# GpSimd gathers of a two-layer graph network, in groups of four with a wait for landed rows

## The chip, the cores and the metric

The kernel runs on one core of one Trainium2 chip. A core has five engines that run their own instruction streams: TensorE (matrix multiplies, PE in the rows), VectorE (DVE), ScalarE (ACT), GpSimd (POOL) and SyncE (SP), and 16 DMA engines that all of them use. The streams meet at semaphores. A DMA adds 16 to its semaphore when all of it has landed. The metric is the time of one execution in microseconds (us) on the device.

## The reference

Two graph networks run over the same graph of 12,500 nodes and 412,500 edges, sorted by their target node.

```python
# L0: two graph convolutions
deg = segment_sum(ew, dst);  dis = where(deg > 0, rsqrt(deg), 0)
conv(x, W, b) = segment_sum((x @ W.T)[src] * (dis[src] * ew * dis[dst])[:, None], dst) + b
x = layernorm(x + conv(relu(conv(x, W1, b1)), W2, b2))
# L1: encoder, two message steps, decoder; ln and mlp(silu) as usual, width 64
n = ln(mlp(x));  e = ln(mlp(edge_attr_8))
for s in range(2):
    e = e + ln(mlp(concat([e, n[src], n[dst]])))
    agg = segment_sum(e, dst)
    n = n + ln(mlp(concat([n, agg])))
x = layernorm(x + mlp(n))
```

What matters here is that a value of the source node, `x[src]` or `n[src]`, is needed for every edge, four times over in the program. The source nodes of neighbouring edges are random.

## The kernel before

**Tiles and passes.** The edges are cut into tiles of 128, one edge to a partition, and a turn handles eight tiles (G = 8). 403 turns cover all edges. Four edge passes run one after the other, each through `edge_loop`: g1 (first convolution, with the edge encoder beside it; rows of 16 floats from `xs_d`), g2 (second convolution; rows of 16 floats from `ys_d`), s0 and s1 (the two message steps; rows of 64 floats from `ta_d`). Between them stand short stages that sum over nodes and run the node networks. The names of the tiles begin with g_ in g1 and g2, and with s_ in s0 and s1.

**A turn.** GpSimd issues eight indirect DMAs (L720). Each fetches the source rows of one tile's 128 edges from DRAM into one of eight buffers `gt`, and adds 16 to that buffer's semaphore `s_g`, so 128 stand for a complete turn. In g1 and g2 VectorE multiplies the rows by the edge weights (L749). In s0 and s1 TensorE transposes the rows (L842), adds the target's part (L848) and the edge's own (L851), and ScalarE and VectorE work on through the network and its normalisation. At the end TensorE sums the edges of one node by a product with a one-hot matrix (L863), and the result goes to DRAM.

**What sets the order.** Each engine has its own stream, written out in `sp`, `pool`, `dve`, `act` and `pe` within `edge_loop`, with the stages of a turn shifted against one another by L_GA, L_PRE, L_LN and so on. `drive` (L569) writes out the first 11 turns, a hardware loop whose body is eight turns, and the last ones. Engines wait through two helpers: `done` waits for a count of another engine's finished turns, and `landed` for a count of landed DMAs. `settle` puts an increment of a semaphore that nobody reads behind a wait; the wait is carried by that instruction. GpSimd's waits before a turn's gathers are for the index tile `ix` (loaded by SyncE, one load for four turns), and for the reader of the buffer eight turns ago (`done` on `p_pre` or `v_msg`).

**The lines that count.** `pool` L708 to L723 issues the gathers. The first reader of a turn's rows is L748/L749 (`landed`, then the product) in the g passes and L839/L842 in the s passes. SyncE's `indices` L683 to L689 waits with `landed` for the turns that read an index buffer before it refills it. Outside the passes GpSimd also gathers with the same kind of instruction: L931 fetches 26 tiles of 128 rows for the node sums, and L944 fetches 98 more behind a wait for two accumulating DMAs (L940).

Of the kernel before, what the change touches and what calls it, by code (L numbers as in the profile page):

```python
# [13 lines left out]
G = 8  # L14
# [41 lines left out]
def build(nc, a, out):  # L56
    ctx = ExitStack()
    with ctx:
# [5 lines left out]
        def mark(name):  # L64
            return Mark(ctx.enter_context(nc.semaphore(name)))
# [503 lines left out]
        def drive(eng, step, tail):  # L569

            for j in range(11):
                step(j, j // 8, j % 8)
            with eng.Fori(1, (NIST - 3) // 8) as i:
                for b in range(3, 11):
                    step(i * 8 + b, i, b)
            for j in range(NIST, NIST + tail):
                step(j, j // 8, j % 8)
# [5 lines left out]
        def stage(j, off):  # L583

            return not isinstance(j, int) or 0 <= j - off < NIST

        def done(eng, sem, j, off):

            v = j - (off - 1)
            if not isinstance(v, int) or v > 0:  # L590
                eng.wait_ge(sem.sem, v + sem.base)

        def landed(eng, sems, n, i, b, off):

            d = len(sems)
            gen = i * (8 // d) + (b - off) // d
            if not isinstance(gen, int) or gen >= 0:
                m = sems[(b - off) % d]
                eng.wait_ge(m.sem, (gen + 1) * (16 * n) + m.base)

        def settle(eng, sem):

            eng.sem_inc(sem, 1)
# [3 lines left out]
        def onehot(eng, P, columns, j):  # L607
# [11 lines left out]
        s_m = [ctx.enter_context(nc.semaphore(f"e_mark{b}")) for b in range(2)]  # L619
        s_ix, s_g, s_z, s_so, s_ro, s_dl = [[mark(f"e_{n}{b}") for b in range(m)]  # L620
                                            for n, m in (("ix", 2), ("g", 8), ("z", 8), ("so", 2), ("ro", 2), ("dl", 2))]

        def edge_loop(tag, FG, table, seg_d, mlp=None, attr=False, expand=False, zsrc=None, zw=None, zout=None, ew2=None):


            L_GA = 2 if expand else 3
# [4 lines left out]
            with ExitStack() as c:  # L631
# [50 lines left out]
                def sp(eng):  # L682
# [22 lines left out]
                            windows(eng, mybir.EngineType.SP, j, b, 0)  # L705
                    drive(eng, step, L_BW if expand or attr else 0)

                def pool(eng):  # L708
                    def step(j, i, b):
                        if stage(j, L_GA):  # L710
                            k, r, h = (b - L_GA) % 8, (b - L_GA) % 4, (b - L_GA) // 4 % 2
                            if r == 0 or isinstance(j, int):
                                eng.wait_ge(s_ix[h].sem, (i + (b - L_GA) // 8 + 1) * 16 + s_ix[h].base)
                            if expand:
                                done(eng, p_pre, j, L_GA + 8)
                            if ew2 is not None:
                                done(eng, v_msg, j, L_GA + 8)
                            settle(eng, s_m[1])
                            for s in range(G):
                                eng.indirect_dma_start(out=gt[k][:, s, :], out_offset=None, in_=table[:, :],  # L720
                                                       in_offset=bass.IndirectOffsetOnAxis(ap=ix[h][:, r * G + s:r * G + s + 1], axis=0),
                                                       ).then_inc(s_g[k].sem, 16)
                    drive(eng, step, L_GA)  # L723
# [100 lines left out]
                def pe(eng):  # L824
# [53 lines left out]
                    drive(eng, step, L_SEG)  # L878

                in_block(nc, {"sync": sp, "gpsimd": pool, "vector": dve, "scalar": act, "tensor": pe})  # L880
                for m in (v_p, p_seg, a_seg):
                    m.passed(NIST)
# [147 lines left out]
        def norm16(eng, x, t1, st):  # L1030
# [14 lines left out]
            return eng.tensor_tensor(x[:, :, :], x[:, :, :], b16(st[2]), ALU.mult)  # L1045

        edge_loop("g1", 16, xs_d, seg80_d, mlp=(e_w1[0], e_b1[0]), attr=True, zout=z_d, ew2=ew)

        def conv1():
# [73 lines left out]

        conv1()
        edge_loop("g2", 16, ys_d, seg16_d, ew2=ew)

        def conv2():
# [220 lines left out]
        cg.close()  # L1348
        node_phase("ne", 16, lambda i: xf[:, i, :], n_w0, n_b0[0], 0, False, nxt=0)
        edge_loop("s0", 64, ta_d, seg64_d, mlp=(e_w1[1], e_b1[1]), expand=True, zsrc=z_d, zw=zw[0], zout=e_d)  # L1350
        node_phase("n0", 128, lambda i: NA[:, i, :], nb_w0[0], n_b0[1], 1, True, nxt=1, edges=1)
        edge_loop("s1", 64, ta_d, seg64_d, mlp=(e_w1[2], e_b1[2]), expand=True, zsrc=e_d, zw=zw[1])
# [51 lines left out]
```

## Time and profile before

| | us |
|---|---|
| median of 3 runs | 18,428.46 (18,419.24 to 18,450.14) |
| profiled execution | 18,413.29 |
| its span, first to last instruction | 18,411.5 |
| GpSimd busy | 13,008.4 (71%) |
| TensorE busy | 10,919.2 (59%) |
| VectorE busy | 7,873.8 (43%) |
| ScalarE busy | 3,029.6 (16%) |

The busy times are sums over the whole program, and the engines run side by side. A row of the groups of instructions gives a line, an engine, an operation, what it writes and reads, how often it ran, its total and mean time, and then the idle time of that engine just before it with what ended that idle time. "Issue" means that nothing the profile shows was waited for. A DMA that GpSimd issues shows on GpSimd for as long as it works on it; the rows land later, and that is not part of its time. PEclk is the granted clock of TensorE as a share of the full 2.4 GHz; 0.5 is the level of 1.2 GHz.

### The profile page before, as it was taken

What the parts mean: (1) busy time and instruction counts of PE and PEld (TensorE: products, weight loads), DVE (VectorE), ACT (ScalarE), POOL (GpSimd) and SP (SyncE); (2) the same over time, 40 slices, a digit from 0 to 9 for tenths busy, and PEclk for the clock granted to TensorE, in tenths of its full rate; (3) what the DMA queues carried; (4) which work ended last, traced back from release to release, by engine and by line L of the source; (5) the groups of instructions that cost most, each with busy time, mean ns of one, the idle gap of its engine ahead of it and who ended that gap; (6) DMA issues with size and microseconds to landing.
All of it is one profiled execution on the core that took longest, in us unless ns stands there. A gap on an engine that the chain in (4) does not pass through costs nothing. (4 is left out here: it accounts for less than half of the span.)

```text
span 18411.5 us, 256036 instructions
## 1 busy us (share of the span) xinstructions
PE 10919.2 (59%) x61970; PEld 8697.4 (47%) x61970; DVE 7873.8 (43%) x22504; ACT 3029.6 (16%) x5247; POOL 13008.4 (71%) x13518
## 2 busy tenths in 40 slices
PE   0566666665233333333387777777766777776767
PEld 0454545554233333333255555555545555555555
DVE  2544444444111111111145655655555555555543
ACT  0233333332000000000021111111121111111111
POOL 2677777777677777777547777777757777777772
PEclk9766666666555555555568888888877877878875
DMA  1222222222111111111135555555534555545440
GB/s 59 62 70 68 70 68 70 68 69 69 21 14 14 14 14 14 14 13 14 12 101 156 156 155 156 155 154 154 157 79 130 131 129 132 129 129 133 129 119 13
DMA packets 2031268, 1570.78 MB, mean 85 GB/s; under 512 B 1340117, under 2 KB 1497177, under 8 KB 2029449
## 3 DMA queue, kind: packets, MB, share of 16 engines
q10 hardware_dynamic: 932082, 898.84, 15.1%
q0 software_dynamic: 446304, 295.04, 11.2%
q1 hardware_dynamic: 652511, 373.44, 7.4%
q14 instruction: 319, 2.61, 0.1%
q8 instruction: 52, 0.85, 0.0%
HBM read 961.50 MB, written 604.22 MB: 85 GB/s over the span
## 5 line engine op out<-in xcount | busy, mean ns | idle before, releaser
L720 POOL DMA_INDIRECT s_gt<-ta_d,s_ix x6448 | 6216.2, 964 | 2331.4 <-issue 1944.4
L863 PE MATMUL psw<-g_R,g_P 128*128 128x80 f32 (+1 forms) x12896 | 2607.2, 365 | 2931.2 <-DVE g_R L749 2612.7
L863 PEld LDWEIGHTS psw<-g_R,g_P 128*128 128x128 f32 x12896 | 2504.1, 298 | 3373.7 <-issue 3373.7
L720 POOL DMA_INDIRECT g_gt<-ys_d,g_ix x3224 | 3055.6, 948 | 1042.6 <-issue 983.0
L720 POOL DMA_INDIRECT g_gt<-xs_d,g_ix x3224 | 3053.1, 947 | 1020.6 <-issue 982.2
L749 DVE TENSOR_TENSOR g_R<-g_gt,ew 128x128 f32<-128x128 f32 x806 | 250.8, 311 | 4567.0 <-DMA g_gt<-ys_d,g_ix 3440.3
L863 PEld LDWEIGHTS psw<-s_R,s_P 128*128 128x128 f32 x12896 | 1772.0, 211 | 628.0 <-issue 621.6
L842 PE MATMUL ps<-ident,s_gt 128*128 128x128 f32 x3224 | 689.7, 352 | 2090.8 <-DMA s_gt<-ta_d,s_ix 2090.1
L863 PE MATMUL psw<-s_R,s_P 128*128 128x64 f32 x12896 | 1675.2, 288 | 13.3 <-DVE s_R L762 8.4
L842 PEld LDWEIGHTS ps<-ident,s_gt 128*128 128x128 f32 x3224 | 446.2, 175 | 2324.2 <-issue 1423.4
L848 PE MATMUL ps<-s_Pt,s_Bw 128*64 128x128 f32 x12896 | 1345.3, 376 | 0.0
L851 PE MATMUL ps<-s_z,zw 128*128 128x512 f32 x1612 | 1324.2, 915 | 0.0
L851 PE MATMUL ps<-g_z,e_w 16*128 16x512 f32 x806 | 548.2, 766 | 1247.4 <-DMA g_z<-in_attr_t 1247.4
L793 ACT ACTIVATE g_sg<-psw 128x640 f32<-128x640 f32 (+1 forms) x806 | 395.7, 491 | 4676.3 <-PE psw L863 4676.3
L608 DVE TENSOR_TENSOR g_P<-ps,dlT 128x1024 f32<-128x1024 f32 x806 | 983.2, 1220 | 396.9 <-PE psw L863 386.9
L848 PEld LDWEIGHTS ps<-s_Pt,s_Bw 128*64 128x64 f32 x12896 | 1057.5, 192 | 199.9 <-issue 199.9
L608 DVE TENSOR_TENSOR s_P<-psw,dlT 128x1024 f32<-128x1024 f32 x806 | 981.5, 1218 | 212.1 <-PE psw L863 211.2
L779 ACT ACTIVATE s_sq<-ps 128x512 f32<-128x512 f32 x806 | 481.5, 597 | 2876.1 <-issue 1884.5
L788 ACT ACTIVATE s_hT<-ps 128x512 f32<-128x512 f32 x806 | 480.9, 597 | 2811.7 <-PE ps L851 2797.2
L831 PE MATMUL ps<-e_w,s_hT 128*128 128x128 f32 x6448 | 931.7, 290 | 2.8 <-ACT s_hT L788 2.8
L754 DVE TENSOR_REDUCE s_ss<-s_sq 128x8 f32<-128x512 f32 x806 | 547.9, 680 | 866.8 <-ACT s_sq L779 813.4
L734 DVE SCALAR_TENSOR_TENSOR s_rT<-ps,gct,s_z 128x512 f32<-128x512 f32 x403 | 302.4, 750 | 1268.4 <-DMA e_d<-s_rT 1260.2
(289 smaller groups left out, 13190.5 us busy)
## 6 DMA issues: line engine op xcount, KB each, us to landing
s_dl<-dl_d SPq DMA_DIRECT2D x404, 512.0 KB
seg_d<-s_sg ACTq DMA_DIRECT2D x806, 256.0 KB
seg_d<-g_sg ACTq DMA_DIRECT2D x403, 320.0 KB
z_d<-g_rT ACTq DMA_DIRECT2D x403, 256.0 KB
s_z<-z_d ACTq DMA_DIRECT2D x403, 256.0 KB
s_Bw<-tb_d ACTq DMA_DIRECT2D x3224, 32.0 KB
s_Bw<-tb_d SPq DMA_DIRECT2D x3224, 32.0 KB
s_gt<-ta_d,s_ix POOLq DMA_INDIRECT x6448
```

The lines of the kernel that those rows point to most:

```text
L608: return eng.tensor_tensor(P[:, :, :], bc(columns.rearrange("p (o e) -> p o e", o=1), [128, G, 128]), bc(dlT[:, bass.ds(j * G, G)].rearran ...
L720: eng.indirect_dma_start(out=gt[k][:, s, :], out_offset=None, in_=table[:, :], in_offset=bass.IndirectOffsetOnAxis(ap=ix[h][:, r * G + s:r ...
L734: eng.scalar_tensor_tensor(out=rT[k][:, :], in0=ps[5][:, :], scalar=gct[1][:, 0:1], in1=zt[kz][:, :], op0=ALU.mult, op1=ALU.add).then_inc( ...
L754: eng.reduce_sum(ss[:, :], sq[k][:, :, :], axis=AX.X)
L779: eng.activation(sq[k][:, :, :].rearrange("p s f -> p (s f)"), ps[2 + k][:, :], ACT.Square).then_inc(a_sq.sem, 1)
L788: eng.activation(hT[k][:, :], ps[k][:, :], ACT.Silu).then_inc(a_h.sem, 1)
L793: eng.activation(sg[k][:, :].rearrange("p (t f) -> p t f", t=G), psw[:, 0:G * SP_].rearrange("p (t f) -> p t f", t=G)[:, :, 0:FS], ACT.Cop ...
L831: eng.matmul(ps[2 + k][:, 128 * q:128 * q + 128], hT[k][:, 128 * q:128 * q + 128], mlp[0][:, :], start=q == 0, stop=False, skip_group_chec ...
L842: eng.matmul(ps[k][:, 128 * q:128 * q + 128], rows[:, 128 * q:128 * q + 128], ident[:, :], start=q == 0, stop=False, is_transpose=True, sk ...
L848: eng.matmul(ps[k][half:half + 64, 128 * q:128 * q + 128], Bw[(b - L_PRE) % 4][:, t, :], Pt[k][:, 128 * t:128 * t + 128], start=False, sto ...
L851: eng.matmul(ps[k][:, :], (e_w0 if attr else zw)[:, :], zt[(b - L_PRE) % DZ][:, :], start=not expand, stop=True, skip_group_check=True).th ...
L863: last = eng.matmul(psw[:, SP_ * t:SP_ * t + FS], P[k][:, s, :], R[k][:, s, :], start=True, stop=True)
```

## The change

GpSimd issues a turn's gathers in two groups of four. Before the first group it now waits until all eight gathers of the previous turn have landed (`landed` with the offset L_GA + 1). Before the second group it waits until the first group has landed: the new `half_landed` waits on the same buffer's semaphore for 64 counts (four gathers of 16) into this generation, a generation being 128 counts, since a buffer comes around every eighth turn. Both waits are followed by `settle`. The gathers themselves, their number, their buffers and every other engine's stream are the same. Since `pool` serves all four passes, all four change.

```diff
+                def half_landed(eng, i, b, k):
+
+                    eng.wait_ge(s_g[k].sem, (i + (b - L_GA) // 8) * (16 * G) + (8 * G + s_g[k].base))
+                    settle(eng, s_m[1])
+
                 def pool(eng):
                     def step(j, i, b):
                         if stage(j, L_GA):
...
                             if ew2 is not None:
                                 done(eng, v_msg, j, L_GA + 8)
+                            landed(eng, s_g, G, i, b, L_GA + 1)
                             settle(eng, s_m[1])
                             for s in range(G):
+                                if s == G // 2:
+                                    half_landed(eng, i, b, k)
                                 eng.indirect_dma_start(out=gt[k][:, s, :], out_offset=None, in_=table[:, :],
```

GpSimd's stream before, at the start of the loop body in g1: two turns, eight gathers each. `e_vmsg` is VectorE's count of finished turns, `e_ix0` the index tile.

```order
L591 ISA [waits e_ix0]
L720 DMA g_gt<-xs_d,g_ix 128x16 [waits e_vmsg]
L720 DMA g_gt<-xs_d,g_ix 128x16 x7
L591 REGISTER_ALU
L720 DMA g_gt<-xs_d,g_ix 128x16 [waits e_vmsg]
L720 DMA g_gt<-xs_d,g_ix 128x16 x7
```

The same two turns in the changed kernel; `e_g7` and `e_g0` are the semaphores of the gathered rows in buffers 7 and 0, and `x3` stands for three more gathers.

```order
L591 ISA [waits e_ix0]
L599 REGISTER_ALU [waits e_vmsg]
L728 DMA g_gt<-xs_d,g_ix 128x16 [waits e_g7]
L728 DMA g_gt<-xs_d,g_ix 128x16 x3
L710 REGISTER_ALU
L728 DMA g_gt<-xs_d,g_ix 128x16 [waits e_g0]
L728 DMA g_gt<-xs_d,g_ix 128x16 x3
L591 REGISTER_ALU
L599 REGISTER_ALU [waits e_vmsg]
L728 DMA g_gt<-xs_d,g_ix 128x16 [waits e_g0]
L728 DMA g_gt<-xs_d,g_ix 128x16 x3
```

Nothing has moved: the gathers stand in the same order, and a wait for gathered rows stands before every fourth. The first wait of a turn is for the buffer of the turn before, the second for the turn's own. (The view leaves the semaphore increments of `settle` out and shows their waits at the next gather.)

## Rows read from the trace of the kernel before

**Rows 1.** Costliest groups of instructions: gathers, and who waits for their rows.

```profile
L720 POOL DMA_INDIRECT s_gt<-ta_d,s_ix x6448 | 6216.2, 964 | 2331.4 <-issue 1944.4
L842 PE MATMUL ps<-ident,s_gt 128*128 128x128 f32 x3224 | 689.7, 352 | 2090.8 <-DMA s_gt<-ta_d,s_ix 2090.1
...
L720 POOL DMA_INDIRECT g_gt<-ys_d,g_ix x3224 | 3055.6, 948 | 1042.6 <-issue 983.0
L720 POOL DMA_INDIRECT g_gt<-xs_d,g_ix x3224 | 3053.1, 947 | 1020.6 <-issue 982.2
L749 DVE TENSOR_TENSOR g_R<-g_gt,ew 128x128 f32<-128x128 f32 x806 | 250.8, 311 | 4567.0 <-DMA g_gt<-ys_d,g_ix 3440.3
```

**Rows 2.** Windows of passes g1, g2, s0, s1: engines' busy us (count), PEclk, DMA share, GB/s.

```profile
504.80:4540.30 4035.50, 2567.68 (x12467) 2043.11 (x12467) 1969.06 (x6432) 1256.04 (x2010) 3053.10 (x3224) 0.69 0.27 69
4861.30:8900.00 4038.70, 1434.75 (x6432) 1402.02 (x6432) 591.54 (x804) 111.59 (x402) 3055.59 (x3224) 0.50 0.12 14
9389.60:13486.50 4096.90, 3114.06 (x20462) 2396.89 (x20462) 2425.44 (x6809) 715.74 (x1204) 3113.81 (x3224) 0.81 0.57 155
13810.80:17896.00 4085.20, 2905.11 (x18860) 2227.92 (x18861) 2185.45 (x6419) 710.77 (x1203) 3102.40 (x3224) 0.80 0.50 130
```

**Rows 3.** Waits of GpSimd: what for, us in total, times, longest.

```profile
POOL s_gt L720 <- issue: 1944.4, 6378, 0.3
POOL s_gt L720 <- DMA s_ix<-in_src_s: 366.3, 2, 282.7
...
POOL s_gt L720 <- PE ps L851: 20.7, 68, 0.3
```

**Rows 4.** Windows, gathers of L720 alone: from a pass's start, busy us (count).

```profile
504.80:3018.30 2513.50, 1901.64 (x2008) 0.69 0.26 69
9389.60:13007.00 3617.40, 2749.38 (x2848) 0.81 0.57 155
13810.80:15917.00 2106.20, 1599.21 (x1664) 0.79 0.50 130
```

**Rows 5.** Timeline in g1: start, us, engine, line, [idle before, releaser].

```profile
3017.18 0.94 POOL L720 DMA_INDIRECT g_gt<-xs_d,g_ix  x1 [0.30 <-issue]
...
3019.58 0.29 DVE L749 TENSOR_TENSOR g_R<-g_gt,ew 128x128 f32<-128x128 f32 x1 [4.23 <-DMA g_gt<-xs_d,g_ix]
```

**Rows 6.** Timeline in s0 and s1: three eighth gathers and the matmuls behind them.

```profile
13006.76 0.94 POOL L720 DMA_INDIRECT s_gt<-ta_d,s_ix  x1 [0.30 <-issue]
...
13009.84 0.66 PE L842 MATMUL ps<-ident,s_gt 128*128 128x128 f32 x4 [2.13 <-DMA s_gt<-ta_d,s_ix]
...
15916.77 1.03 POOL L720 DMA_INDIRECT s_gt<-ta_d,s_ix  x1 [0.30 <-issue]
...
15919.94 0.90 PE L842 MATMUL ps<-ident,s_gt 128*128 128x128 f32 x3 [2.98 <-DMA s_gt<-ta_d,s_ix]
...
15927.18 0.94 POOL L720 DMA_INDIRECT s_gt<-ta_d,s_ix  x1 [0.30 <-issue]
...
15932.32 0.69 PE L842 MATMUL ps<-ident,s_gt 128*128 128x128 f32 x2 [5.18 <-DMA s_gt<-ta_d,s_ix]
```

**Rows 7.** Chain that ended last, from the node sums after s1: start, us, what.

```profile
17918.71 0.02 POOLq L32
17918.73 0.77 issue
17919.50 0.94 POOL n_ns_L L931
...
17950.69 2.31 DMA n_ns_L<-seg_d,lidx
17953.00 0.04 issue
...
18008.71 0.27 issue
```

**Rows 8.** Windows in s0 at a low and a high clock, columns as in rows 2.

```profile
9410.00:9437.00 27.00, 23.21 (x104) 16.76 (x105) 14.03 (x45) 3.17 (x6) 20.56 (x22) 0.51 0.35 85
10470.00:10500.00 30.00, 21.06 (x165) 16.71 (x165) 19.73 (x54) 5.38 (x9) 22.96 (x24) 0.90 0.54 144
```

## The prediction

> **What bounds the kernel now.** I read the list of costliest groups first. Its top three rows are the gathers of the edge passes on GpSimd: 12,896 of them at 0.95 to 0.96 us each, and ahead of nearly every one GpSimd is idle with "issue" as the cause, 1,944.4 us over 6,378 of the s gathers, 0.30 us each [rows 1]. Second, the busy time by stage, one window for each edge pass [rows 2]: the four passes take 4,035.5, 4,038.7, 4,096.9 and 4,085.2 us, and each holds 3,224 gathers, so one gather leaves every 1.25 to 1.27 us in all four, whatever else the pass does. The passes differ widely in their other work (TensorE is busy for 1,435 us in g2 and 3,114 us in s0), yet their lengths agree within 1.5%. That is the sign of a common limit, and the only thing they share in equal number is the gathers. Third, the waits of GpSimd: its two starts of an s pass apart, all it ever waits for in them is 20.7 us for TensorE, a place where the 0.30 us between gathers is merely named otherwise [rows 3]. The other engines, by contrast, wait for gathered rows: VectorE's L749 for 4,567.0 us, TensorE's L842 for 2,090.8 us [rows 1]. So GpSimd sets the pace: 8 gathers, 10.0 us a turn in the g passes and 10.15 us in the s passes. Anything that lengthens GpSimd's turn lengthens the program, 403 times in each of four passes.
>
> Today GpSimd never waits for a gather to land. It generates the next one while the rows of the last are on their way, so the landing time is wholly hidden.
>
> **The change, part by part.** No gather, load or computation is added or taken away. GpSimd gets two waits a turn: before the first gather for all eight gathers of the turn before, before the fifth for the first four of its own turn. That is 403 waits in the middle of turns and 402 between turns, 805 a pass, 3,220 in all. Behind the waiting instruction stand only gathers on GpSimd's queue, and behind these, through the rows, VectorE (g passes) and TensorE (s passes). SyncE's loads of indices wait for landed rows as before and have a longer turn to do it in, so they cost nothing; if that cover went, GpSimd would wait for the indices too, as it does at a pass's start [rows 3].
>
> A wait costs the time from the start of the group's fourth gather until its rows are there (A), and from there to the start of the next gather (B), less the 1.25 us after which that gather would have started anyway.
>
> A, in the g passes: 2,008 gathers, which is 251 turns of eight, start before 3018.30 [rows 4], so the gather at 3017.18 is the eighth of its turn. VectorE's L749, which waited 4.23 us for exactly these rows, starts at 3019.58 [rows 5]: 2.40 us. Two rows of the chain at the program's end say the same of a gather of 256-byte rows in a quiet stretch: 2.31 us from its start to its landing, and 0.04 us more until TensorE starts [rows 7]. I take 2.38 us. The bounds are 2.31 us and the 3.1 us of the s rows below.
>
> A, in the s passes: the counts 2,848 and 1,664 (356 and 208 turns) make the gathers at 13006.76 and 15916.77 the eighth of theirs [rows 4]; TensorE's L842 starts 3.08 and 3.17 us later, and in a bad turn, 15927.18 to 15932.32, 5.14 us later [rows 6]. These are eighth gathers. For the fourth no row shows a waiter, so it lies between the quiet 2.31 us and these. Their DMA engines are busy for 57% and 50% of the pass, against 27% and 12% in g [rows 2], and a turn that is longer by two fifths spreads the same bytes over more time (57% becomes about 40%). I take 2.70 us as the mean over both kinds of wait, near the middle of 2.31 and 3.17; the bounds are 2.31 and 3.17 us.
>
> B: the code puts the wait on a semaphore instruction of its own (`settle`), and the gather comes behind it. The chain shows such a place: GpSimd's queue instruction at 17918.71 takes 0.02 us, then come 0.77 us of issue, then the first gather at 17919.50 [rows 7]. So 0.79 us. The other bound is a gather that carries its wait itself: 0.27 us from the landing at 18008.71 to the gather [rows 7]. I take 0.79 us, because the form of the instructions is the one that the change writes. In running turns that delay is hidden since the sequencer is ahead of the gathers; a wait that ends late exposes it.
>
> The sum: g, 2.38 + 0.79 - 1.25 = 1.92 us for each of 1,610 waits, 3,091 us. s, 2.70 + 0.79 - 1.25 = 2.24 us for 1,610 waits, 3,606 us. Together 6,697 us. The profiled execution took 18,413.3 us (its span is 18,411.5), which gives 25,110 us; the median of the runs shown is 15 us above the profiled one, so I predict 25,125 us.
>
> What the rest does meanwhile: a turn becomes 13.8 us in g and 14.6 us in s. In s, TensorE's work has to fit into that even if its clock falls, as it well may when TensorE is idle for more of the time. In s0 the stretch 9410 to 9437 ran at 0.51 of full clock (the 1.2 GHz level) with 104 matmuls, 2.04 turns at the 50.8 recorded matmuls that a turn has (20,462 over 403), so 11.4 us busy and 13.2 us elapsed for a turn [rows 2, 8]. At 0.90 it is 30 us for 165 matmuls, 9.2 us a turn. 13.2 is below 14.6, so TensorE stays covered at either level, by a margin of 1.4 us, and costs nothing in the sum. Outside the passes nothing changes.
>
> **The rivals.**
>
> 1. Calmer queues. In the traces landing takes longer where the DMA engines are busier (2.40 us at a share of 0.27, about 3.1 us at 0.50 to 0.57) [rows 2, 4 to 6]. If the longer turn takes all of that away, s lands in 2.40 us too: 1,610 x 1.94 = 3,123 us in place of 3,606, so 24,640 us. Against it: the bytes of a turn still come in bursts right behind the rows that landed. The Trainium skill, DMA: Bandwidth & Descriptors, section "Latency and other measured facts", says that lighter HBM load makes the fixed part of a DMA smaller; by that rule the outcome is this rival's, and the two kinds of pass above lean the same way.
>
> 2. The quick restart. If the next gather starts 0.27 us after the landing, because GpSimd's queue has it decoded while it waits, each wait is 0.52 us cheaper: 3,220 x 0.52 = 1,674 us less, 23,450 us. For it: the row at 18008.71. Against it: there the wait sits on the gather, and here on an instruction ahead of it.
>
> 3. Crowded s passes. The waits end at a fixed point of the turn, and the stores and loads that landed rows release may fall on the next group each time. With 3.17 us instead of 2.70 that is 1,610 x 0.47 = 757 us more, 25,880 us. TensorE at 1.2 GHz with a turn of 15.5 us, if its elapsed 13.2 us grew by the longer waits, would give about the same (806 x 0.9 = 725 us).
>
> 4. Not slower. One mechanism could do it: gathers that leave an emptied queue follow each other faster, since the 0.30 us between them might be the price of those still under way. It would need a group of four to take 5.0 us with its wait, so the steps between four gathers could take only 5.0 - 2.38 - 0.79 = 1.83 us, 0.61 us each. The engine alone is busy 0.94 us with one [rows 5, 7], so it breaks even nowhere; even with the 0.30 us gone entirely, 9,660 steps x 0.30 = 2,898 us come off and 22,230 us remain. It could otherwise come about only if the waits were satisfied when reached. The thresholds are 64 and 128 counts into a turn's generation, 16 a gather, so they name the gathers just issued, and I give this little.
>
> **How the numbers follow.** Forecast 0.67; calmer queues 0.12; quick restart 0.07; crowded s passes 0.13; not slower 0.01. The likeliest is 25,125 us. The ends of all unknowns together would be 22,700 us (2.31 and 0.27 us everywhere: 3,220 x 1.33 = 4,283) and 27,150 us (3.17 and 0.79 everywhere: 3,220 x 2.71 = 8,726). The range of 24,300 to 25,950 us holds the forecast, calmer queues and crowded s passes; it leaves out the quick restart and the tails of the rest. The cheapest case that I give weight to is still thousands of us above the 0.2% (37 us) that a measurement of this kernel can tell from no change, so slower has 0.99 and faster and same share the rest.
>
> **What the changed profile would show.** Right: idle time ahead of GpSimd's gathers in two of eight, released by a DMA of the gathered tile: A + B less the gather's own 0.94 us, 2.23 us in g and 2.55 us in s; six of eight still 0.30 us apart; pass lengths near 5,580 us (g) and 5,890 us (s); GpSimd's busy time unchanged near 13,008 us while its share falls to 52%. Calmer queues: s passes as long as g passes plus the 50 us that they differ now. Quick restart: gathers that start 0.3 us after landing and passes about 420 us shorter than I say. Crowded: s passes above 6,200 us. Gathers closer than 1.25 us within a group would speak for the fourth rival. I would be wrong outright if the idle ahead of the gathers stayed at 0.30 us throughout, or if TensorE or VectorE no longer waited for gathered rows in the s passes.

## The result, and the profile after

The changed kernel takes 24,823.69 us (median of 8 runs, 24,798.81 to 24,862.75), the one before 18,430.99 us in the same comparison (8 runs, 18,409.26 to 18,450.14). The ratio is 1.3469 with a 95% interval of 1.3454 to 1.3484. The forecast was 25,125 us: the kernel is slower as predicted, inside the range, and 301 us less slow than the likeliest case. The profiled execution took 24,844.34 us, its span 24,842.6 us.

The groups of instructions on GpSimd show where the time went. The columns are those of [rows 1].

```profile
L728 POOL DMA_INDIRECT s_gt<-ta_d,s_ix x6448 | 6150.7, 954 | 5746.3 <-issue 2957.4 <-DMA s_gt<-ta_d,s_ix 2410.3 <-DMA s_ix<-in_src_s 378.6
L728 POOL DMA_INDIRECT g_gt<-ys_d,g_ix x3224 | 3040.3, 943 | 2587.9 <-issue 1306.5 <-DMA g_gt<-ys_d,g_ix 1214.9 <-DMA g_ix<-in_src_s 59.8
L728 POOL DMA_INDIRECT g_gt<-xs_d,g_ix x3224 | 3040.1, 943 | 2584.7 <-issue 1430.5 <-DMA g_gt<-xs_d,g_ix 1109.0 <-DMA g_ix<-in_src_s 38.4
```

The counts are the same, and the busy times even a little lower. All that grew is the idle time ahead of the gathers. In g it was 1,042.6 + 1,020.6 us [rows 1] and is 2,587.9 + 2,584.7: 3,109 us more. In s it was 2,331.4 and is 5,746.3: 3,415 us more. The gathers themselves are 28 us (g) and 66 us (s) shorter. The net of 6,430 us is the whole difference of the two spans, 6,431 us, so the rest of the program adds nothing to it.

The windows of the four passes, with the columns of [rows 2] (span, TensorE, its weight loads, VectorE, ScalarE, GpSimd, granted clock, DMA share, GB/s):

```profile
504.40:6090.80 5586.40, 2753.47 (x12473) 2224.32 (x12473) 2014.34 (x6432) 1264.40 (x2012) 3040.10 (x3224) 0.63 0.19 50
6412.30:11980.70 5568.40, 1434.74 (x6432) 1402.11 (x6432) 587.29 (x804) 111.36 (x402) 3040.30 (x3224) 0.50 0.08 10
12468.10:18183.80 5715.70, 3300.52 (x20462) 2565.76 (x20462) 2413.03 (x6821) 718.82 (x1204) 3050.09 (x3224) 0.72 0.41 111
18524.00:24326.80 5802.80, 3155.72 (x18862) 2398.63 (x18862) 2207.11 (x6431) 718.90 (x1204) 3100.55 (x3224) 0.73 0.35 92
```

The g passes are where they were forecast (5,580 us). The s passes came out at 5,716 and 5,803 us instead of 5,890. TensorE's clock in them fell from 0.81 and 0.80 to 0.72 and 0.73, while its work in s0, 3,300 us, still fits easily into 5,716 us.

Two waits seen from close by. The timeline of g2 (start, us, engine, line, in brackets the idle before and its releaser); the first gather shown is the fifth of its turn:

```profile
9002.09 0.94 POOL L728 DMA_INDIRECT g_gt<-ys_d,g_ix  x1 [2.13 <-DMA g_gt<-ys_d,g_ix]
9003.34 0.94 POOL L728 DMA_INDIRECT g_gt<-ys_d,g_ix  x1 [0.30 <-issue]
9004.59 0.95 POOL L728 DMA_INDIRECT g_gt<-ys_d,g_ix  x1 [0.30 <-issue]
9005.84 0.94 POOL L728 DMA_INDIRECT g_gt<-ys_d,g_ix  x1 [0.30 <-issue]
9008.30 0.29 DVE L757 TENSOR_TENSOR g_R<-g_gt,ew 128x128 f32<-128x128 f32 x1 [12.22 <-DMA g_gt<-ys_d,g_ix]
9008.96 0.94 POOL L728 DMA_INDIRECT g_gt<-ys_d,g_ix  x1 [2.17 <-DMA g_gt<-ys_d,g_ix]
```

Three steps of 1.25 us, then one of 3.12 us: the rows of the gather at 9005.84 reach VectorE 2.46 us after it starts, and GpSimd's next gather comes 0.66 us after VectorE has begun. VectorE had been idle for 12.22 us.

The same place in s0, with TensorE as the reader:

```profile
15009.30 0.94 POOL L728 DMA_INDIRECT s_gt<-ta_d,s_ix  x1 [0.30 <-issue]
15011.94 1.09 PE L850 MATMUL ps<-ident,s_gt 128*128 128x128 f32 x4 [6.07 <-DMA s_gt<-ta_d,s_ix]
15012.57 0.95 POOL L728 DMA_INDIRECT s_gt<-ta_d,s_ix  x1 [2.32 <-issue]
```

Here the step is 3.27 us. The releaser is named "issue" although it is the same wait: the 2.32 us of idle, not the name of the releaser, identifies a waited gather. TensorE and VectorE still wait for rows at every turn, as the list of costliest groups says:

```profile
L850 PE MATMUL ps<-ident,s_gt 128*128 128x128 f32 x3224 | 885.0, 430 | 5077.2 <-DMA s_gt<-ta_d,s_ix 5077.2
...
L757 DVE TENSOR_TENSOR g_R<-g_gt,ew 128x128 f32<-128x128 f32 x806 | 235.9, 293 | 7794.6 <-DMA g_gt<-ys_d,g_ix 4973.4
```

TensorE waited 2,090.8 us for gathered rows before [rows 1] and waits 5,077.2 us now.

One thing had not been foreseen. Once in every body of the hardware loop, that is once in eight turns and always in the same one of the eight, the second gather of a turn does not follow at 1.25 us. The timeline of g1:

```profile
3360.22 0.94 POOL L728 DMA_INDIRECT g_gt<-xs_d,g_ix  x1 [2.17 <-issue]
3362.28 0.94 POOL L728 DMA_INDIRECT g_gt<-xs_d,g_ix  x1 [1.11 <-issue]
3363.52 0.95 POOL L728 DMA_INDIRECT g_gt<-xs_d,g_ix  x1 [0.30 <-issue]
```

The step is 2.06 us, 0.81 us too long. With 49 bodies a pass and four passes this is about 158 us in all.

### The profile page after: what moved, and what is told of

It is laid out like the page before. It is cut to its first block and busy times, and to the rows that moved or that the text cites. A ratio compares the mean times of both kernels' runs of the same rounds, so it can differ in the third digit from the quotient of the medians.

```text
span 24842.6 us, 258542 instructions
## 1 busy us (share of the span) xinstructions
PE 11554.2 (47%) x61970; PEld 9228.5 (37%) x61970; DVE 7916.3 (32%) x22504; ACT 3046.7 (12%) x5247; POOL 12913.5 (52%) x13518
## 5 line engine op out<-in xcount | busy, mean ns | idle before, releaser
L728 POOL DMA_INDIRECT s_gt<-ta_d,s_ix x6448 | 6150.7, 954 | 5746.3 <-issue 2957.4
L871 PE MATMUL psw<-g_R,g_P 128*128 128x80 f32 (+1 forms) x12896 | 2700.4, 375 | 5089.7 <-DVE g_R L757 4142.7
L871 PEld LDWEIGHTS psw<-g_R,g_P 128*128 128x128 f32 x12896 | 2592.9, 307 | 5532.9 <-issue 5510.2
L728 POOL DMA_INDIRECT g_gt<-ys_d,g_ix x3224 | 3040.3, 943 | 2587.9 <-issue 1306.5
L728 POOL DMA_INDIRECT g_gt<-xs_d,g_ix x3224 | 3040.1, 943 | 2584.7 <-issue 1430.5
L850 PE MATMUL ps<-ident,s_gt 128*128 128x128 f32 x3224 | 885.0, 430 | 5077.2 <-DMA s_gt<-ta_d,s_ix 5077.2
L850 PEld LDWEIGHTS ps<-ident,s_gt 128*128 128x128 f32 x3224 | 576.8, 217 | 5308.3 <-issue 3333.3
L856 PE MATMUL ps<-s_Pt,s_Bw 128*64 128x128 f32 x12896 | 1592.8, 428 | 0.0
L856 PEld LDWEIGHTS ps<-s_Pt,s_Bw 128*64 128x64 f32 x12896 | 1270.0, 224 | 266.5 <-issue 229.5
L749 DVE TENSOR_SCALAR s_Pt<-s_dl,iop 128x1024 f32<-128x1024 bf16 x806 | 621.1, 771 | 1447.4 <-PE ps L859 1434.7
L859 PEld LDWEIGHTS ps<-g_z,e_w 16*128 16x128 f32 x806 | 182.0, 240 | 2034.4 <-DMA g_z<-in_attr_t 1982.5
```

Source lines behind the costliest of these rows:

```text
L749: eng.tensor_scalar(Pt[t % 2][:, :], dl[h][:, t % 2 * G * 128:(t % 2 + 1) * G * 128], iop[:, 0:1], None, ALU.is_equal).then_inc(v_pt.sem, 1)
L850: eng.matmul(ps[k][:, 128 * q:128 * q + 128], rows[:, 128 * q:128 * q + 128], ident[:, :], start=q == 0, stop=False, is_transpose=True, sk ...
L856: eng.matmul(ps[k][half:half + 64, 128 * q:128 * q + 128], Bw[(b - L_PRE) % 4][:, t, :], Pt[k][:, 128 * t:128 * t + 128], start=False, sto ...
L859: eng.matmul(ps[k][:, :], (e_w0 if attr else zw)[:, :], zt[(b - L_PRE) % DZ][:, :], start=not expand, stop=True, skip_group_check=True).th ...
L871: last = eng.matmul(psw[:, SP_ * t:SP_ * t + FS], P[k][:, s, :], R[k][:, s, :], start=True, stop=True)
```

## The experiments

The theory that they test is the one on record: each wait costs landing (A) plus restart (B) less the hidden 1.25 us, and nothing else. Where one run was made its time has no interval; the kernel before took 18,386 to 18,454 us in all the runs that stood beside these experiments.

The experiments ran on several chips, and landing is not quite the same on all. Pass g2 shows it, with edits that leave its traffic alone. The eighth gather of a turn lands there in a mean of 2.27 to 2.28 us in the four kernels on chip 14 (one wait a turn, four waits, older rows, drain). It takes 2.33 us in the four on chip 4 (the quick restart, more load, the paced kernel, the first version of L741). In the three on chip 8 it takes 2.35 us, as in the kernel before and in the changed one (2.35 us each). Each chip was used in one session only, so chip and session can't be told apart here. For a kernel of 3,220 waits 0.02 us is 64 us, and 0.08 us is 258 us. The kernel before, which hides its landing, shows nothing of it: its medians beside the experiments are 18,412 to 18,432 us.

**One wait a turn, and four.** The first kernel leaves out the wait in the middle of a turn (1,608 waits are left), the second waits after every two gathers (6,444).

```diff
 # one wait a turn
-                                if s == G // 2:
-                                    half_landed(eng, i, b, k)
 # four waits a turn
+                                if s and s % 2 == 0:
+                                    part_landed(eng, i, b, k, s)   # 16 * s counts into the generation
```

> Only the wait between turns is kept (one per turn, 402 a pass), the one in the middle of a turn is left out. Theory (each wait adds landing + restart - 1.25 us, independent of the others): in the changed kernel 3,220 waits cost 6,431 us of span, 2.00 us each, so 1,608 waits cost about 3,215 us: 21,640 us. Rival (eight gathers in a row load the queues more than four, so the eighth lands late again in the s passes, 3.1 us as before): 806 x 0.55 us more, 22,080 us. Rival (the cost is that of groups as such and not of the count of waits): near 24,800 us.

> Four waits a turn, one ahead of every second gather, 6,444 in all. Theory: 6,444 x 2.00 us = 12,890 us, 31,300 us; in the s passes a little less, since the queues are calmer still: 31,000 us. Rival (part of a wait's cost is a fixed toll of the turn and not of the wait): clearly below 30,000 us.

Measured: 22,011.76 us with one, 31,380.34 us with four. Over the profiled execution of before that is 2.24 us a wait (3,598.5 / 1,608) and 2.01 us (12,967 / 6,444), against 2.00 us in the changed kernel (6,431 / 3,220). Cost per wait is thus nearly constant from two to four waits a turn, as the theory says; with the changed kernel's landing in g2 (2.35 us for 2.27) the four-wait kernel would come to some 2.09 us, an estimate. With one wait it is 0.24 us higher, nearer to the rival's 22,080 us than to the forecast's 21,640. The rows that are waited for land in a mean of 2.66 us over the four passes there, where the changed kernel has 2.47 us: 0.19 us. The late second gather of each loop body is spread over half as many waits: 0.05 us more. The rival put all of it on the s passes, and that is only partly so, as the groups of the one-wait kernel show:

```profile
L726 POOL DMA_INDIRECT s_gt<-ta_d,s_ix x6448 | 6198.2, 961 | 4284.3 <-issue 3149.6 <-DMA s_gt<-ta_d,s_ix 746.6 <-DMA s_ix<-in_src_s 345.7
L726 POOL DMA_INDIRECT g_gt<-xs_d,g_ix x3224 | 3041.4, 943 | 1950.4 <-issue 1586.4 <-DMA g_gt<-xs_d,g_ix 318.5 <-DMA g_ix<-in_src_s 38.2
...
L726 POOL DMA_INDIRECT g_gt<-ys_d,g_ix x3224 | 3041.2, 943 | 1802.0 <-issue 1349.2 <-DMA g_gt<-ys_d,g_ix 386.5 <-DMA g_ix<-in_src_s 59.7
```

g1 (`xs_d`) has 148 us more idle than g2 (`ys_d`), while in the changed kernel the two differ by 3 us. Landing in g1 thus changes with the kernel too (2.70 us here, 2.35 us there), and not in the s passes alone.

**The same number of waits, for older rows.** Before the first gather the wait is for the turn before last, so that two groups of four have been issued since. Before the fifth it is for the turn before, one group ago.

```diff
-                            landed(eng, s_g, G, i, b, L_GA + 1)
+                            landed(eng, s_g, G, i, b, L_GA + 2)
...
                                 if s == G // 2:
-                                    half_landed(eng, i, b, k)
+                                    landed(eng, s_g, G, i, b, L_GA + 1)
+                                    settle(eng, s_m[1])
```

> As many waits as in the changed kernel, but each for rows issued a group or more earlier: before the first gather the turn before last, before the fifth the turn just before. Landing (2.4 us) plus restart (0.77 us) is 3.2 us, shorter than a group of four (5.0 us). Theory (only exposed landing costs): no difference from the kernel before, ratio 0.998 to 1.002. Rival (a wait costs its restart of 0.77 us even when what it waits for lands while gathers are still queued): 1,612 x 0.77 = 1,240 us more, ratio 1.067. Rival (the instructions of the waits cost by themselves, 0.1 us each): ratio 1.017.

Measured: 18,433.93 us (median of 10 runs), ratio to before 1.0001 (0.9991 to 1.001). The number of waits and of settling instructions is that of the changed kernel, and they cost nothing that can be measured. GpSimd's waits in this kernel (total, times, longest):

```profile
POOL s_gt L725 <- issue: 1878.4, 6158, 0.6
...
POOL g_gt L725 <- DMA g_gt<-ys_d,g_ix: 122.5, 402, 0.3
```

402 gathers of g2 now name the gathered tile as their releaser, yet none waits more than 0.3 us: the row is a wait that was satisfied in time and lies inside the usual gap. This is the plainest evidence of the study: waiting for rows is free as long as one more group is on its way, and 6,400 us dear when none is.

**A drain in place of the waits.** GpSimd's `drain` before the first and the fifth gather, no semaphore wait for rows.

```diff
                             settle(eng, s_m[1])
+                            eng.drain()
                             for s in range(G):
+                                if s == G // 2:
+                                    eng.drain()
```

> No wait for landed rows: GpSimd drains at the same two places, so that the next gather is handed over only when the fourth one is done on the engine. This leaves the restart and takes the landing away. Theory (restart is about 0.77 us from the moment that releases GpSimd's queue): step of 0.94 + 0.77 = 1.71 us in place of 1.25, 3,224 x 0.46 = 1,480 us more, 19,910 us. Rival (restart is short where the engine has only just stopped): within 200 us of 18,430 us. Rival (a drain includes the landing): near 24,800 us.

Measured: 24,833.32 us, the changed kernel again, and not the 19,910 us of an empty engine. The timeline of g1 and the group of g2:

```profile
3002.42 0.94 POOL L724 DMA_INDIRECT g_gt<-xs_d,g_ix  x1 [0.31 <-issue]
...
3005.54 0.94 POOL L724 DMA_INDIRECT g_gt<-xs_d,g_ix  x1 [2.17 <-issue]
```

```profile
L724 POOL DMA_INDIRECT g_gt<-ys_d,g_ix x3224 | 3040.9, 943 | 2596.9 <-issue 2537.1 <-DMA g_ix<-in_src_s 59.8
```

The step is 3.12 us. By the semaphore events of the trace the next gather starts 0.90 to 0.94 us after the rows have landed, in every one of the 3,220 places, and the `drain` itself ends 0.20 us after the landing. A drain on GpSimd thus lasts here until its indirect DMAs have landed. The expectation for it was wrong, and its rival right. That the total comes within 10 us of the changed kernel is partly luck: the restart is 0.13 us longer, the rows land 0.07 us sooner on this chip, and the late second gather does not occur.

**The restart.** In the turns that are written out ahead of and behind the loop, the settling instruction goes ahead of the wait, so that the gather carries the wait itself.

```diff
+                            if isinstance(j, int):
+                                settle(eng, s_m[1])
+                                landed(eng, s_g, G, i, b, L_GA + 1)
...
+                                    half_landed(eng, i, b, k, isinstance(j, int))   # without settle in these turns
```

> The changed kernel, but in the turns that are written out (the first 11 steps and the last ones of each pass, outside the hardware loop) the two waits for landed rows are carried by the gather behind them instead of by the semaphore instruction ahead of it. Theory: in those turns a gather starts 0.27 us after the landing, as the one behind the accumulating DMAs did, so the idle before it is 2.35 + 0.27 - 0.94 = 1.7 us, against 2.2 us in the loop; the total moves by under 20 us (24,810 us). Rival (the restart is 0.77 us wherever the wait sits): 2.2 us idle in the written-out turns too.

The third, fourth and fifth gather of a written-out turn of g1:

```profile
508.07 0.94 POOL L733 DMA_INDIRECT g_gt<-xs_d,g_ix  x1 [0.30 <-issue]
509.32 0.95 POOL L733 DMA_INDIRECT g_gt<-xs_d,g_ix  x1 [0.31 <-issue]
511.87 0.94 POOL L733 DMA_INDIRECT g_gt<-xs_d,g_ix  x1 [1.61 <-DMA g_gt<-xs_d,g_ix]
```

The step is 2.55 us in place of 3.12. So B is a matter of the instruction that carries the wait: 0.77 us when it stands ahead of the gather, and 0.26 us when it is the gather, in all the written-out turns of the four passes by the semaphore events. The quick restart exists, but the change does not write it. The kernel took 24,725.46 us, 119 us below the changed kernel's profiled execution, where under 20 us was expected. 88 waits by 0.5 us are 44 us. Most of the rest goes with the chip: rows in g2 land in 2.33 us for 2.35, in the loop too, and 3,220 waits by 0.02 us are 64 us.

**More and less traffic in the s passes.** One kernel adds a second load of `dl` (a broadcast to 128 partitions) to every second turn; the other fetches in the loop only 32 of 512 columns of `z` and 128 of 2,048 of `dl`, so that it computes with stale values there.

```diff
 # more load
+                            eng.dma_start(dx[h][:, :], dl_d[bass.ds(j * (G * 128), 2 * G * 128)].partition_broadcast(128)
+                                          ).then_inc(s_dx[h].sem, 16)
 # less load
+                    W = 512 if isinstance(j, int) or attr else 32
+                    eng.dma_start(zt[k][:, 0:W], src[bass.ds(j - L_Z, 1), :, 0:W].rearrange("o p n -> p (o n)")).then_inc(s_z[k].sem, 16)
```

> The changed kernel with one more load in the s passes: SyncE fetches the broadcast row of dl a second time (512 KB every second turn) into tiles that nobody reads. g1 and g2 are untouched. Theory (landing grows with what the DMA engines do beside it): mean landing in s rises from 2.5-2.6 us to about 2.8 us, 1,610 x 0.25 = 400 us more, 25,230 us. Rival (landing depends on where in the turn the wait falls and hardly on the load): within 100 us of 24,824 us.

> The changed kernel with less to load in the s passes: inside the hardware loop the edge's own values z and the row dl are fetched only in part (32 of 512 and 128 of 2,048 columns), so the s passes compute with stale values there. About 480 KB a turn of some 1,500 KB are gone; waits and gathers are the same. Theory (what landing costs above the 2.36 us of the g passes comes from the transfers beside it): mean landing in s falls from 2.55 to about 2.42 us, 1,610 x 0.13 = 210 us less, 24,610 us. Rival (rows of 64 floats take longer to land than rows of 16 whatever runs beside them): within 50 us of 24,824 us.

Measured: 25,151.36 us with more, 24,726.67 us with less. The gathers of the s passes, with more load and then with less:

```profile
L734 POOL DMA_INDIRECT s_gt<-ta_d,s_ix x6448 | 6136.8, 952 | 6110.0 <-issue 3052.6 <-DMA s_gt<-ta_d,s_ix 2690.6 <-DMA s_ix<-in_src_s 366.8
```

```profile
L730 POOL DMA_INDIRECT s_gt<-ta_d,s_ix x6448 | 6127.7, 950 | 5653.7 <-issue 2933.1 <-DMA s_gt<-ta_d,s_ix 2369.0 <-DMA s_ix<-in_src_s 351.6
```

More load (DMA share 0.41 to 0.45 in s0, 0.35 to 0.39 in s1) makes 364 us more idle, near the 400 us expected. The mean landing over fourth and eighth gathers is 2.81 us, as expected, on a chip whose rows otherwise land 0.02 us sooner. Less load (0.30 and 0.25) takes only 93 us off, nearly all of it in s1 (5,724 us for 5,803; s0 5,706 us for 5,716). That is neither the 210 us of the theory nor the under 50 us of its rival; the g passes are within 2 us of the changed kernel's, so it is no matter of the chip. So traffic is a cause of late rows, but not in proportion to the share, and s does not become as quick as g when a quarter of the traffic is gone.

**The turn's length without any wait.** The kernel before, with a memset of 1.40 us on GpSimd ahead of the first and the fifth gather.

```diff
+                                if s % 4 == 0:
+                                    m = eng.memset(pace[s // 4][:, :], 0.0)
```

> The kernel before, no wait for landed rows, but GpSimd zeroes a tile of 128 x 1536 ahead of the first and the fifth gather of every turn, so that a turn grows to roughly the 14 us of the changed kernel while gathers still follow within 1.25 us of each other and nothing waits for landing. It tells why the eighth gather of a turn in the s passes lands sooner in the changed kernel (2.55 and 2.64 us on average) than in the kernel before (3.03 and 3.27). Theory (a slower turn loads the DMA engines less): 2.5 to 2.7 us here too. Rival (gathers that follow at once delay the one before them, and the wait keeps them away): 3.0 us or more here. The total is no matter: 18,430 us plus 3,224 times the length of one such fill.

```profile
L724 POOL MEMSET s_pace<- 128x1536 f32 x1612 | 2250.9, 1396 | 370.0 <-DMA s_ix<-in_src_s 369.5
```

Measured: 22,522.35 us, a turn of 12.5 to 12.7 us and not the 14 us aimed at. What this kernel is for is the landing time of eighth gathers when nothing waits for them. From the semaphore events of the traces, mean us from the start of a turn's eighth gather to its semaphore:

| kernel | turn, us | g1 | g2 | s0 | s1 |
|---|---|---|---|---|---|
| before | 10.0 to 10.2 | 2.42 | 2.35 | 3.03 | 3.27 |
| one wait a turn | 11.9 to 12.7 | 2.70 | 2.27 | 2.69 | 2.99 |
| paced, no waits | 12.5 to 12.7 | 2.72 | 2.33 | 2.78 | 2.93 |
| changed kernel | 13.8 to 14.4 | 2.35 | 2.35 | 2.55 | 2.64 |
| four waits a turn | 17.3 to 18.9 | 2.38 | 2.27 | 2.50 | 2.39 |
| changed, more load | | | | 2.57 | 3.05 |
| changed, less load | | | | 2.55 | 2.49 |

The expected 2.5 to 2.7 us and the rival's 3.0 us or more were both missed, with 2.78 and 2.93 us between them. The kernel cannot decide on the rival either (gathers that follow at once delay the one before them). Its memset stands between the eighth gather and the next one, which starts 2.50 us after the eighth in g2, when the rows have landed. So nothing follows at once in it, as nothing does in the kernels that wait.

Other rows decide for the g passes. In g2 the eighth gather lands in 2.35 us before, where the next follows after 1.25 us, and in 2.35 us in the changed kernel, where the next comes after the landing. On chip 14 the kernel with older rows (followed) and the drain kernel (not followed) have 2.27 and 2.28 us. Gathers that follow do not delay the rows there. In the s passes every kernel without followers also has a longer turn, so the rival stays open for the step from before to the others. Among the kernels without followers a longer turn goes with earlier eighth gathers: 2.7 to 3.0 us at 12.4 to 12.7 us, 2.55 and 2.64 us at 14.2 and 14.4 us, 2.50 and 2.39 us at 18.7 and 18.9 us. But length is not all: in the four-wait kernel the fourth gathers of a turn land in 2.78 us (s0) and 3.25 us (s1), later than those of the changed kernel (2.49 and 2.65 us).

g1's 2.70 and 2.72 us at 12 to 12.5 us, between 2.42 and 2.35 at the shorter and the longer turn, are another place where length alone does not explain it. That a transfer of g1's falls upon the eighth gather at that length is my reading of it and is not shown.

**A way to a quicker kernel.** The s gathers of before have a mean of 964 ns where those of g have 948 [rows 1]. 335 of the 6,448 take over 1.1 us, and each of these overlaps VectorE's L741, which makes the one-hot matrix. They are a part of the 1,100 gathers that overlap it at all. A long one in s0 of the kernel before:

```profile
13389.09 0.74 DVE L741 TENSOR_SCALAR s_Pt<-s_dl,iop 128x1024 f32<-128x1024 bf16 x1
13389.26 1.39 POOL L720 DMA_INDIRECT s_gt<-ta_d,s_ix  x1 [0.30 <-issue]
13390.95 0.94 POOL L720 DMA_INDIRECT s_gt<-ta_d,s_ix  x1 [0.30 <-issue]
```

Four versions of that line were run, all on the kernel before: a `tensor_tensor` with the same column broadcast from SBUF; the same with `dl` in float32; `tensor_scalar` with `dl` in float32; and a `tensor_tensor` whose second operand lies in PSUM.

```diff
 # in the first, second operand in SBUF:  bc(iop[:, 0:1], [128, G * 128])
 # in the last:
+                    if expand:
+                        eng.tensor_copy(psw[:, 640:641], iop[:, :])
...
-                            eng.tensor_scalar(Pt[t % 2][:, :], dl[h][...], iop[:, 0:1], None, ALU.is_equal)...
+                            eng.tensor_tensor(Pt[t % 2][:, :], dl[h][...], bc(psw[:, 640:641], [128, G * 128]), ALU.is_equal)...
```

> The kernel before with one edit in the s passes: VectorE's comparison L741 is a tensor_tensor against a broadcast column instead of a tensor_scalar. In the s passes of the kernel before 335 of 6,448 gathers take over 1.1 us (0.944 is the rule) and every one of them overlaps this tensor_scalar, 129 us in all. Theory (that instruction keeps GpSimd from its memory for as long as it runs): all s gathers take 0.944 us, the s passes shrink from 4,097 and 4,085 us to about 4,040 us each, 100 us less, ratio 0.9945; VectorE gets 0.45 us a turn more to do, which the 10 us turn covers. Rival (the overlap is chance, or the plain form blocks as well): ratio 0.999 to 1.001 and the long gathers stay.

> The kernel before, but the row of target columns dl is kept and loaded as float32 instead of bfloat16 (1,024 KB instead of 512 KB every second turn), and VectorE's comparison L741 is a tensor_tensor of float32 operands, the form of L608, which overlaps gathers in g1 and g2 without making any of them long. Theory (the 16-bit input of L741 is what blocks GpSimd): no gather above 1.1 us, s passes 4,040 us each, 100 us less, ratio 0.9945. Rival (the blocking comes from something else that falls at the same place, the transfers of the s passes above all): long gathers remain or grow with the added bytes, ratio 1.00 to 1.01.

> The same float32 row, with L741 left a tensor_scalar. Theory (the 16-bit input blocks): as e9, ratio 0.9945. Rival (the form of the instruction blocks, where it reads float32 too): ratio 1.000 or above, and the gathers that overlap L741 are still long.

> The kernel before with L741 as a tensor_tensor whose second operand, the column of partition numbers, lies in PSUM instead of SBUF. So far the gathers that L741 overlaps became longer with it whatever its input type and form (the 0.74 us form made one 1.39 us long, the 1.22 us form 1.88 us), while L608, of the same size and with its column row in PSUM, lengthens none in g1 and g2. Theory (a long VectorE instruction with both operands in SBUF keeps GpSimd waiting until it ends): no s gather above 1.1 us, s passes 4,040 us each, 110 us less, ratio 0.994. Rival (it is something else in L741, its output for one): ratio 1.008 to 1.010, as with the two earlier tensor_tensor forms, long gathers of 1.9 us.

Measured, as ratio to before: 1.0086 (1.0072 to 1.01); 1.0101 (1.0084 to 1.0118); 1.001 (1.000 to 1.002); and 0.9921 (0.9907 to 0.9934) for the last, at 18,269.17 us. The theory held for the last alone. The rivals of the second and the third came true in their numbers; the first is slower than its rival had it (1.001 at most). The first three keep the long gathers, float32 input or not, and in the two `tensor_tensor` forms with both operands in SBUF they are longer than before:

```profile
13396.02 1.22 DVE L741 TENSOR_TENSOR s_Pt<-s_dl,iop 128x1024 f32<-128x1024 bf16 x1
13396.18 1.88 POOL L720 DMA_INDIRECT s_gt<-ta_d,s_ix  x1 [0.30 <-issue]
13398.36 0.94 POOL L720 DMA_INDIRECT s_gt<-ta_d,s_ix  x1 [0.30 <-issue]
```

In both timelines the long gather ends 0.82 us after L741 does (13390.65 after 13389.83; 13398.06 after 13397.24): it stands still until VectorE is done. That is the rule and not a pair of cases. In the kernel before, all 208 gathers that start at least 0.1 us into L741, with 0.25 us or more of it to run, end 0.81 to 0.83 us after it. In the first version all 594 such gathers do, within 0.02 us. A `tensor_scalar` that starts in the first 0.4 us of a gather (329 cases) makes the gather longer too (1.06 us in the mean) and itself keeps its 0.75 us; the `tensor_tensor` does not (262 cases, 0.94 us). With the column in PSUM the same instruction takes as long (1.21 us), and a gather beside it is not touched (of 1,420 that overlap it none takes over 0.97 us):

```profile
13310.24 1.21 DVE L743 TENSOR_TENSOR s_Pt<-s_dl,psw 128x1024 f32<-128x1024 bf16 x1
13310.86 0.94 POOL L720 DMA_INDIRECT s_gt<-ta_d,s_ix  x1 [0.30 <-issue]
```

```profile
L720 POOL DMA_INDIRECT s_gt<-ta_d,s_ix x6448 | 6084.6, 944 | 2304.9 <-issue 1945.9 <-DMA s_ix<-in_src_s 339.8 <-PE ps L853 19.2
...
L743 DVE TENSOR_TENSOR s_Pt<-s_dl,psw 128x1024 f32<-128x1024 bf16 x806 | 976.9, 1212 | 356.3 <-PE ps L853 202.3 <-issue 145.1 <-DMA s_dl<-dl_d 8.6
```

The gathers' busy time falls from 6,216.2 to 6,084.6 us, 131.6 of the 153.9 us by which the span falls. The Trainium skill, SBUF — State Buffer, section "SBUF: two separate sides", says that VectorE and GpSimd share one pair of ports as an exclusive lock, which VectorE takes in its two-port modes, and with two SBUF inputs against a GpSimd operation that reads SBUF. The traces agree that one blocks the other, with 1.39 and 1.88 us for a gather that meets L741 with both operands in SBUF and 0.94 us for one beside the PSUM form. They do not show which of the two cases the `tensor_scalar` is. In one thing they differ from the section, which lets whichever starts first keep the ports for its whole instruction: the `tensor_scalar` that started in the first 0.4 us of a gather was not held up at all. This version is 0.8% faster than the kernel before, and so beats both kernels.

## Why the prediction was right, and where it was off

**The bound.** Right. GpSimd's gathers set the pace in all four passes, and each microsecond added to GpSimd's turn appeared in the span: 6,430 us of net idle against 6,431 us of span.

**The mechanism.** Right, and shown from two sides: as many waits for rows one or two groups older cost nothing (ratio 1.0001), and the cost goes with the number of exposed waits (2.00 us each for 3,220, 2.01 us for 6,444, and 2.24 us for 1,608).

**A and B in g.** Right. Per waited gather the idle time is (5,172.6 - 98.2 for `ix` - 4,836 x 0.305 of the usual gaps - 79 of the loop's extra step) / 1,610 = 2.19 us, so A + B = 3.13 us where 3.17 was used. The semaphore events give 2.35 for A and 0.77 for B. The pass lengths are 5,586 and 5,568 us for 5,580.

**B in s.** Right as well, 0.77 us; in s, too, the gathers within a group keep their 1.25 us.

**A in s: the term that was mis-sized.** (5,746.3 - 378.6 - 4,836 x 0.305 - 79) / 1,610 = 2.37 us of idle, A + B = 3.31 us, A = 2.54 us where the sum took 2.70. The rows I had were eighth gathers in a turn of 10.15 us (3.08 and 3.17 us), and I went to the middle between these and the quiet 2.31 us. In a turn of 14.3 us the eighth gathers land in a mean of 2.55 and 2.64 us and in a median of 2.46 us, the fourth in a mean of 2.49 and 2.65 us (these have in them the gathers that L741 lengthens, which the 2.54 us leaves out). Most waits are nearly as quick as in g, and a tail of late ones makes the mean. The middle put the landing 0.16 us too high. In us, s against the forecast: -290 for A + B, -65 for gathers that now meet L741 less often, +79 for the extra step in the loop, -276 in all, and 3,349 - 3,606 = -257 by the groups of instructions; most of the 19 us between them is a longer wait for the indices (378.6 us for 366.3). In g: -61, -28, +79, in all -10.

**The rest of the 301 us.** 267 are in the sum (6,430 for 6,697). The remaining 34 come from the step between the profiled execution and the median: 15 us were added, and the changed kernel's profiled execution lies 21 us above its median.

**The rivals.** Calmer queues (24,640 us) had the direction right and about half of its 483 us came true: s lands in 2.54 us, between its 2.40 and the 2.70 of the forecast. By the rule of the Trainium skill, DMA: Bandwidth & Descriptors, section "Latency and other measured facts", a lighter load shortens the fixed part: from before to after the mean landing went from 3.03 and 3.27 to 2.55 and 2.64 us as the DMA share went from 0.57 and 0.50 to 0.41 and 0.35. But at a share of 0.30 s0 was hardly quicker than at 0.41 (10 us in the pass), so share is not the whole of it. The quick restart (23,450 us) did not occur; where a gather carried its wait itself it did. Crowded passes did not come about: TensorE's clock fell as foreseen (0.72 and 0.73), and it cost nothing. Gathers within a group never came closer than 1.25 us, so the fourth rival had nothing.

**Not foreseen.** The step of 2.06 us once in each loop body, about 158 us. It hid part of what the s passes gained, and some of the forecast's closeness is luck of this kind: without that step the median would be near 24,666 us (24,824 - 158), next to the 24,640 us of calmer queues. Its cause is not settled. It occurs in all kernels that wait for the rows just issued with a semaphore (also in the one with more and the one with less load), and neither in the kernel before, nor with older rows, nor with the drain, nor in the paced kernel.

## What to carry to other kernels

In this kernel a wait for rows that were just issued costs their whole landing and the restart of the queue, less one step, each time; the same wait for rows one group older costs nothing. Where a queue of DMAs is the bound, ask of every wait what is still on its way when it ends. And where GpSimd issues the transfers, look at the longest of them and at what VectorE does beside them: an operand moved to PSUM freed 0.8% here, in spite of a slower instruction.

## What the runs showed of the hardware that was not expected

- A `drain` on GpSimd waits for its indirect DMAs to land: it ends 0.20 us after the landing, and the next gather starts 0.90 us after it.
- The restart after an exposed wait is 0.77 us if a separate instruction carries the wait, and 0.26 us if the gather does.
- A gather of 128 rows that starts while VectorE runs L741 ends 0.82 us after it: 1.39 us beside an instruction of 0.74 us, 1.88 us beside one of 1.22 us, and 0.94 us if that instruction has an operand in PSUM.
- Landing of eighth gathers took from 2.27 to 3.27 us in the mean of a pass in the kernels of the table, by the pass, the length of the turn and the traffic beside it. In g2 the gathers that follow make no difference (2.35 us with and without them).
- In g2 landing was 2.27 to 2.28 us in the runs on one chip, 2.33 us on another and 2.35 us on a third, the same within 0.01 us for all kernels on one chip. The kernel before, which hides it, has the same time on all within 0.2%.
